# One product for sums and denominators, later weight preparation, and shared groups among the last attention turns

**Profiler page.** One profiled execution on the slowest core, in us unless ns is written; L12 is line 12 of the kernel. 1 busy time (PEld: TensorE's weight loads), 2 busy tenths in 40 slices (PEclk: granted clock), 3 DMA queues, 4 the chain that ended last, 5 costly groups with the idle time before them and its releaser, 6 DMA issues.

```text
span 504.4 us, 11243 instructions
## 1 busy us (share of the span) xinstructions
PE 378.6 (75%) x3226; PEld 275.9 (55%) x3227; DVE 285.9 (57%) x895; ACT 204.5 (41%) x535; POOL 257.0 (51%) x447
## 2 busy tenths in 40 slices
PE   2568898868997987676551666999999999998630
PEld 0445565536654655444331554787777777876520
DVE  4644666617975597865335352454444445444797
ACT  1124355535443454233212132566555555662210
POOL 0344233145568665575583561476767677774000
PEclk9979999959997899995655797999999999999985
DMA  8534333100011111121120265344444545411976
GB/s 269 170 94 140 117 94 93 25 6 21 22 32 55 68 46 47 49 102 65 63 87 35 84 236 174 113 144 149 141 129 146 162 138 166 151 52 25 323 235 249
DMA packets 35353, 56.95 MB, mean 113 GB/s; under 512 B 7081, under 2 KB 26352, under 8 KB 35312
## 3 DMA queue, kind: packets, MB, share of 16 engines
q1 hardware_dynamic: 28400, 38.60, 25.3%
q0 software_dynamic: 6912, 17.84, 9.4%
HBM read 32.33 MB, written 24.53 MB: 113 GB/s over the span
## 4 chain that ended last, share of the span: by engine, by line
PE 44%; DVE 18%; POOL 15%; issue 15%; DMA 4%; ACT 4%; SPq 1%; POOLq 0%; DVEq 0%; ACTq 0%
PE bank L1388 14%; POOL tokens_by_expert L555 7%; PE bank L1404 7%; PE bank L1378 4%; DVE rt L818 2%; PE bank L1202 2%; PE bank L1182 2%; PE bank L1312 2%; DVE mx L671 2%; PE bank L1138 2%; DMA w_f<-results_by_token 2%; POOL pw_out L487 2%; PE bank L1397 2%; DVE w_f L941 2%; DMA scratch<-in_wmod 1%
## 5 line engine op out<-in xcount | busy, mean ns | idle before, releaser
L583 POOL DMA_INDIRECT results_by_token<-scratch,isel x80 | 78.2, 977 | 49.7 <-DVE scratch L933 27.8
L1388 PE MATMUL bank<-w_f,qt 128*128 x320 | 85.2, 390 | 1.2 <-ACT qt L1096 0.7
L1096 ACT ACTIVATE qt<-bank,mod_cols 128x128 f32<-128x128 f32 x160 | 64.3, 453 | 53.0 <-PE bank L1378 52.4
L555 POOL DMA_INDIRECT tokens_by_expert<-zrow,idx x64 | 62.9, 983 | 37.1 <-DVE idx L757 21.5
L919 DVE TENSOR_TENSOR qt<-qt,bank 128x128 f32<-128x128 f32 x80 | 23.1, 288 | 79.2 <-ACT qt L1104 79.2
L1388 PEld LDWEIGHTS bank<-w_f,qt 128*128 128x128 f32 x320 | 55.7, 194 | 7.5 <-issue 2.2
L818 DVE RECIPROCAL rt<-bank 128x256 f32<-128x256 f32 x16 | 28.1, 1757 | 43.6 <-PE bank L1202 43.3
L1404 PE MATMUL bank<-w_f,qt 128*128 x160 | 47.9, 382 | 0.0
L1138 PE MATMUL bank<-cb_s 128*128 128x512 bf16 x120 | 40.5, 409 | 4.1 <-DVE mx L671 4.1
L671 DVE TENSOR_REDUCE mx<-bank 128x4 f32<-128x512 f32 x64 | 39.6, 680 | 3.0 <-PE bank L1162 3.0
L1378 PE MATMUL bank<-cf_s,xt 128*128 128x128 f32 x160 | 31.7, 283 | 11.9 <-issue 11.9
(11 more groups left out here) (194 smaller groups left out, 762.0 us busy)
## 6 DMA issues: line engine op xcount, KB each, us to landing
xt<-tokens_by_expert SPq DMA_DIRECT2D x80, 144.0 KB, 2.2
w_f<-results_by_token SPq DMA_DIRECT2D x16, 512.0 KB, 4.7
w_f<-in_wbig SPq DMA_DIRECT2D x16, 432.0 KB, 4.4
tokens_by_expert<-zpad SPq DMA_DIRECT2D x17, 144.0 KB
x_all<-in_x SPq DMA_DIRECT2D x16, 128.0 KB, 3.7
out<-x_all SPq DMA_DIRECT2D x16, 128.0 KB, 2.9
vv<-vv SPq DMA_DIRECT2D x31, 48.0 KB, 1.9
results_by_token<-scratch,isel POOLq DMA_INDIRECT x80
```

Of the source, the lines that this page charges most:

```text
L555: g.indirect_dma_start(out=z_dram, out_offset=bass.IndirectOffsetOnAxis(ap=idx[:, n, k:k + 1], axis=0), in_=zrow[:, n, :], in_offset=None) ...
L583: g.indirect_dma_start(out=y_dram, out_offset=bass.IndirectOffsetOnAxis(ap=isel[:, i:i + 1], axis=0), in_=fy[:, i % 4, :], in_offset=None, ...
L1096: a.activation(ht[:, i, k, :], banks[BK_FT + i][:, P * k:P * (k + 1)], ACT.Identity, bias=mod_cols[:, k:k + 1], scale=mod_cols[:, 2 + k:3 ...
L1388: last = mm(banks[BK_FG + i][:, 0:2 * F], ht[:, i, k, :], w_f[:, bass.ds(offs[0][t.d % UN] + (2 * GU + 2 * F * k), 2 * F)], start=(k == 0) ...
```

**Timings so far.**

| what | before |
|---|---|
| median of 3 runs | 511.04 us (507.31 to 511.17) |
| profiled execution, its own time and span | 506.49 us, 504.4 us |
| TensorE busy | 378.6 us (75%) |
| VectorE busy | 285.9 us (57%) |
| ScalarE busy | 204.5 us (41%) |
| GpSimd busy | 257.0 us (51%) |
| mean granted TensorE clock | 0.893 |
| scatters of token rows (L555) | 64, 983 ns each |

**Reference program.**

```python
mod = (silu(c) @ wmod)                      # sa, ca, ga, sb, cb, gb; ga and gb kept away from zero
h = layernorm(x) * (1 + ca) + sa
h = rmsnorm(h) * rms_w
q, k, v = h @ wq, h @ wk, h @ wv            # 16 heads on 4 key heads, head size 16, rope on q and k
mask = (qi >= ki) & (qi - ki <= 64)
attn = softmax(mask(q k^T / 4)) v
x = x + ga * (attn @ wo)
h = layernorm(x) * (1 + cb) + sb
w = route(h)                                # 16 experts, 4 per token, from the 2 best of 4 groups
routed = sum_e w[:, e] * ((silu(h @ g_e) * (h @ u_e)) @ d_e)        # F = 128
shared = (silu(h @ sg) * (h @ su)) @ sd                             # F = 256
x = x + gb * (routed + shared)
```

**Patch.** Sums and denominators come from one product: v's slot of 32 columns holds 16 values, a column of ones, and zeros. The result is copied, transposed so that tokens lie on partitions, divided there by the 16 denominators of each token, and transposed back for the projection, which moves behind the score pass. The shifts of the two layer norms and the rope addition go from GpSimd to VectorE. The weight loads take six turns instead of eight; gating of the down weights and their high and low split move to the ends of turns 7 to 11. The setup of the modulation gates moves from turn 1 to turns 2 and 3, and wo loads in one transfer instead of eight. Three of the four shared chunks now run ahead of the expert stage; two of them begin in turns 20 and 21.

```diff
-VW = 3 * HD
+VW = 2 * HD
-NCA = NC // 2
+NCA = 3
 # tensor engine, values(n)
                 for b2 in range(2):
-                    for den in range(2):
-                        for i2 in range(2):
-                            for g_ in range(NKV):
-                                to = banks[BK_C][SLOT * g_:SLOT * (g_ + 1), D * den:D * (den + 1)].rearrange("p (i q) -> p i q", q=P)
-                                c0 = HD - HD * i2
-                                w = ones_v[:, c0:c0 + SLOT] if den else vv[:, n % 3, 1 - b2, g_, c0:c0 + SLOT]
-                                p_ = pt[g_].rearrange("p (b i t q) -> p b i t q", b=2, i=2, t=2)[:, b2, :, i2, :]
-                                last = mm(to[:, :, BLK * b2:BLK * (b2 + 1)], w, p_, start=(i2 == 0), stop=(i2 == 1))
-                last.then_inc(s_od, 1)
+                    for g_ in range(NKV):
+                        to = banks[BK_C][SLOT * g_:SLOT * (g_ + 1), :].rearrange("p (i q) -> p i q", q=P)
+                        last = mm(to[:, :, BLK * b2:BLK * (b2 + 1)], vv[:, n % 3, 1 - b2, g_, :], pt[g_][:, D * b2:D * (b2 + 1)],
+                                  start=True, stop=True)
+                last.then_inc(s_pv, 1)
 # tensor engine, turn j
                 if live(n3):
                     max_pass(n3)
+                if j == NT + 4:
+                    gate_up(0)
+                if j == NT + 5:
+                    gate_up(2)
                 if live(n5):
-                    pe.wait_ge(s_at, n5 + 1)
-                    for k in range(KD):
-                        last = mm(banks[BK_C][:, 0:D], attnt[:, P * k:P * (k + 1)], wo_s[:, k, :], start=(k == 0), stop=(k == KD - 1))
-                    last.then_inc(s_wo, 1)
+                    pe.wait_ge(s_ot, n5 + 1)
+                    for i in range(NI):
+                        last = tr(banks[BK_C][:, P * i:P * (i + 1)], ot[:, P * i:P * (i + 1)], ident)
+                    last.then_inc(s_on, 1)
...
+                if live(n5):
+                    pe.wait_ge(s_at, n5 + 1)
+                    for k in range(KD):
+                        last = tr(banks[BK_C][:, P * k:P * (k + 1)], attn[:, P * k:P * (k + 1)], ident)
+                    last.then_inc(s_atr, 1)
...
                 if live(n4):
+                    score_mask(n4, 2)
                     score_mask(n4, 3)
                     score_pass(n4)
                 if live(n3):
                     pe.wait_ge(s_mxr, NKV * (n3 + 1))
                     tr(banks[BK_D][0:NH, 0:P], mx[:], ident).then_inc(s_mtr, 1)
+                if live(n5):
+                    pe.wait_ge(s_att, n5 + 1)
+                    for k in range(KD):
+                        last = mm(banks[BK_C][:, 0:D], attnt[:, P * k:P * (k + 1)], wo_s[:, k, :], start=(k == 0), stop=(k == KD - 1))
+                    last.then_inc(s_wo, 1)
...
+                if j == NT + 4:
+                    down(0)
+                if j == NT + 5:
+                    gate_up(3)
 # vector engine, turn j
                 if live(n5):
-                    v.reciprocal(rec, banks[BK_C][:, D:2 * D]).then_inc(s_rc, 1)
-                    v.tensor_tensor(attnt, banks[BK_C][:, 0:D], rec, ALU.mult).then_inc(s_at, 1)
+                    pv = banks[BK_C][:].rearrange("p (h d) -> p h d", h=NH)
+                    dve.wait_ge(s_on, n5 + 1)
+                    v.reciprocal(rden[:], pv[:, :, HD]).then_inc(s_rd, 1)
...
+                    v.tensor_tensor(attn.rearrange("p (h d) -> p h d", h=NH), pv[:, :, 0:HD], bc(rden[:], 2, HD), ALU.mult).then_inc(s_at, 1)
 # vector engine, setup
                 if j == 0:
                     setup_rows()
-                if j == 1:
-                    setup_copies()
+                    setup_weights()
+                if j == 3:
                     setup_rest()
 # GpSimd, turn j
-                if j == 9:
-                    pool.wait_ge(s_whi, 2)
-                    for at, n_, to in ((0, 2 * GU, 0), (DOWN0, 2 * D, 2 * GU)):
-                        g.tensor_tensor(ws_lo[:, to:to + n_], w_f[:, at:at + n_], ws_hi[:, to:to + n_].bitcast(F32),
-                                        ALU.subtract).then_inc(s_wlo, 1)
...
-                    g.tensor_tensor(qk_s[:, :, 0:HD], rope_a.rearrange("p (n d) -> p n d", d=HD),
-                                    rope_b.rearrange("p (n d) -> p n d", d=HD), ALU.add).then_inc(s_ro, 1)
...
+                for at, n_, to in {9: ((0, 2 * GU, 0),), 10: ((DOWN0, 2 * D, 2 * GU),)}.get(j, ()):
+                    pool.wait_ge(s_whi, j - 8)
+                    g.tensor_tensor(ws_lo[:, to:to + n_], w_f[:, at:at + n_], ws_hi[:, to:to + n_].bitcast(F32),
+                                    ALU.subtract).then_inc(s_wlo, 1)
 # tensor engine, after the turns
-            gate_up(0)
-            gate_up(1)
-            down(0)
-            pe.wait_ge(s_lgr, NT)
+            finish(0, 0)
+            down(2)
+            finish(0, 1)
+            gate_up(4)
+            pe.wait_ge(s_x1, NT)
             ranks(len(BATCHES) - 1, banks[BK_C][:, 0:HW])
...
```

More of the change, by code:

```diff
@@ L188, in build @@
         mt = sb("mt", [NH, P])
-        z, h, rec, attnt, ga_row, h32 = (rt[:, i, :] for i in (0, 1, 2, 3, 5, 6))
+        z, h, attn, attnt, ga_row, h32 = (rt[:, i, :] for i in (0, 1, 2, 3, 5, 6))
         ssq = tiny[:, 0:1]
@@ L235, in build @@
         s_ex = sem("probs_ready")
-        s_od = sem("sums_and_denominators")
-        s_rc = sem("denominators_inverted")
-        s_at = sem("attnt_ready")
+        s_pv = sem("weighted_values")
+        s_ot = sem("sums_copied")
+        s_on = sem("sums_transposed")
+        s_rd = sem("denominators_inverted")
+        s_at = sem("attn_ready")
+        s_atr = sem("attn_transposed")
+        s_att = sem("attnt_ready")
         s_wo = sem("attn_projected")
@@ L389, in _ @@
                 sp.dma_start(wmod_b[:, k, :], wmod[P * k:P * (k + 1), 2 * D:6 * D]).then_inc(s_wmod2, 16)
-            rows = wo.rearrange("(t i g d) n -> g i d t n", t=2, i=2, g=NKV)
-            for g_ in range(NKV):
-                for i in range(2):
-                    at = SLOT * g_ + HD * i
-                    sp.dma_start(wo_s[at:at + HD, :, :], rows[g_, i]).then_inc(s_small, 16)
+            sp.dma_start(wo_s[:], wo.rearrange("(k p) n -> p k n", p=P)).then_inc(s_small, 16)
             sp.dma_start(gw_s[:], gate_weight.rearrange("(k p) n -> p k n", p=P)).then_inc(s_small, 16)
@@ L416, in body @@
                         sp.dma_start(qt[row:row + 1, n % 3, :, :], mt[NKV * g_:NKV * (g_ + 1), :]).then_inc(s_md, 16)
-                if j < NT // 2:
-                    for i in (2 * j, 2 * j + 1):
+                if j < 6:
+                    for i in range(3 * j, min(3 * j + 3, NT)):
                         sp.dma_start(w_f[:, i * WCH:(i + 1) * WCH], wbig[i, :, :]).then_inc(s_wl, 16)
@@ L656, in setup_rest @@
                 chain(v.tensor_scalar(mod_cols[:, 2:4], mod_cols[:, 2:4], 1.0, None, ALU.add))
[L657 to L660, removed]
+                chain(gate(ga_row, attn, attnt, ga_row))
+                chain(gate(gb_row[:], attn, attnt, gb_row[:]))
+                chain(gate(mod_cols[:, 4:6], attn[:, 0:2], attnt[:, 0:2], mod_cols[:, 4:6]))
+                dve.wait_ge(s_small, 48)
                 chain(v.tensor_tensor(wo_s[:], wo_s[:], bc(ga_row, 1, KD), ALU.mult))
@@ L663, in setup_rest, with maxima @@
                 step[0] = 0
-            def maxima(n):
-                for g_ in range(NKV):
+            def maxima(n, groups):
+                for g_ in groups:
                     dve.wait_ge(s_sc, NKV * n + g_ + 1)
@@ L802, in low, with add_shared @@
                 v.tensor_tensor(a_lo[i], aa[i], a_hi[i].bitcast(F32), ALU.subtract).then_inc(s_alo, 1)
[L804 to L809, removed]
+            def add_shared(ci, pr):
+                dve.wait_ge(s_ytr, ci * 2 + pr + 1)
+                n = TPC * ci + 2 * pr
+                v.tensor_tensor(x_all[:, n:n + 2, :], banks[BK_YT][:].rearrange("p (t d) -> p t d", t=2),
+                                x_all[:, n:n + 2, :], ALU.add).then_inc(s_fin, 1)
             def body(j):
                 n1, n2, n3, n5, n6 = j - 1, j - 2, j - 3, j - 5, j - 6
[L813 to L817, removed]
-                    v.reciprocal(rec, banks[BK_C][:, D:2 * D]).then_inc(s_rc, 1)
-                    dve.wait_ge(s_rc, n5 + 1)
-                    if n5:
-                        dve.wait_ge(s_wo, n5)
-                    v.tensor_tensor(attnt, banks[BK_C][:, 0:D], rec, ALU.mult).then_inc(s_at, 1)
+                i = j % 2
+                if live(n1) or live(n6):
+                    dve.wait_ge(s_pow, j)
+                if live(n1):
+                    if n1 >= 2:
+                        dve.wait_ge(s_z, n1 - 1)
+                    v.scalar_tensor_tensor(nm[:, i, 0:1], mv[:, 0, n1 % 2, 0:1], -1.0, pw_out[:, i, 0:1], ALU.mult, ALU.mult).then_inc(s_nm1, 1)
+                if live(n6):
+                    if n6 >= 2:
+                        dve.wait_ge(s_z2, n6 - 1)
```

(173 more changed lines are left out.)

127 lines of the change are left out of this document (67 added, 60 removed).

**Predicted.** Attention turns run on all engines at once, with TensorE and VectorE carrying most. The terms summed to 31 us off, taken as 25 because some would land on the same waits: 486 us, between 466 and 504 us.

**After the run.** Change in run time: +3.5%.

| what | before | after |
|---|---|---|
| median | 511.1 us (507.3 to 519.2, 10 runs) | 527.3 us (526.5 to 531.7, 10 runs) |
| after over before | | 1.035, 95% interval 1.031 to 1.040 |
| profiled execution, its own time and span | 506.5 us, 504.4 us | 527.7 us, 525.9 us |
| mean granted TensorE clock | 0.893 | 0.836 |
| TensorE busy | 378.6 us | 409.1 us |

A forecast was written before the change was run, and what follows sets the result against it.

The forecast's parts named there:

- A turn gains 0.5 to 0.9 us from the single product and the small reciprocal: Attention turns where TensorE or VectorE binds: net 0.5 to 0.9 us less per turn, about 8 us over sixteen turns.
- the term of the product: Attention on TensorE: one product with a ones column needs a quarter of the columns, about 0.65 us in place of 2.6.
- Splitting the weight preparation over turns frees 7 us of turn 9: Turn 9, where the weight split holds up the chain: split over turns and put behind h, about 7 us go.
- Turns that wait for scatters gain less: Attention turns that wait for GpSimd's scatters: less than 0.5 to 0.9 us each, within about 8 us over sixteen turns.
- Setup moved to later turns saves 4 us: Weight setup that kept VectorE from 18.3 to 25.2 us moves to later turns: about 4 us saved.
- Shared groups in the holes save 8 us before the first expert tile: Shared groups fill TensorE's holes from 260 to 300 us: about 8 us off between last logits and first expert tile.
- One chunk less at the end saves 4 us: The end, VectorE busy 19.5 of 25 us: one group fewer saves perhaps 4 us, bounded by loads of results.
- The other side: the longer chain adds 2 us a turn, 518 us: Attention turns: longer in-order chain, late projection add 2 us to each of sixteen, about 518 us; slower by over 1%: 0.07.

**Why the prediction was wrong.**

It forecast 486 us, a gain of 25, and the kernel took 527.3 us, 3.5% more than before. The main cause is shown: the place that GpSimd's preparation of the weights (gating of the down weights, split into high and low halves) was given. Each turn of the attention pipeline opens with one inverse root on GpSimd, which gives the layer norms of two tiles their scales; a turn is counted here from one such root to the next. The change puts the preparation right ahead of the next root. The root comes late, and TensorE, which has less to do ahead of the normalised rows than before, waits there and in most turns then runs its products at a lower clock. With the preparation alone moved to GpSimd's idle time in the middle of the turn, the otherwise unchanged new kernel took 512.3 us (ratio to before 1.002, 0.999 to 1.006): 15.0 of the 16.2 us of loss. So the step that failed first is the one that booked this preparation as a gain of 7 us.

The gain that was forecast is then still missing. With the scatters moved to the middle of the turn as well the kernel took 499.1 us, and with the projection moved ahead of the score pass in addition 490.7 us (0.962, 0.953 to 0.971), near the 486 forecast. Not all of that is a loss that the change had caused: the scatters stood at the same place before, and what moving them would give the kernel before was not tried.

- **A turn gains 0.5 to 0.9 us from the single product and the small reciprocal.** Right in size where the inverse root is in time: turn 6 takes 10.88 us at the full clock against 11.73 us for the undisturbed turns 7 and 8 of the kernel before, and with the weight preparation alone moved to the middle of the turn, three turns running take 10.6 to 10.9. That is luck in part, for the term of the product was mis-sized. The trace has 16 matmuls of 256 columns for 64 of 128, half of the columns and not a quarter, and at the full clock the product takes 1.0 us instead of 1.9, not 0.65 instead of 2.6. The six transposes take 0.86 us of that back, so TensorE is busy for 10.33 us in such a turn against 10.47; what the turn gains is mostly waiting. Wrong as a sum, which was to be 8 us over sixteen turns: turns 10 to 17 grew from 112.5 to 135.5 us. Work saved on TensorE was priced as time saved, and the waits and the clock were put at nothing: in these eight turns TensorE waited 14.5 us for the rows of the second layer norm, against 5.1 before, and its clock was 0.72 instead of 0.94. With the product done three times over, the kernel took 529.6 us, within the noise of the 527.3 without: the work put back filled part of the waits.
- **Splitting the weight preparation over turns frees 7 us of turn 9.** Turn 9 did fall, from 19.1 to 13.2 us. But each piece of 2.36 us of gating, in the turns 7, 8, 10 and 11, and the split beside it, was put between the low half of h2 and the next inverse root, where GpSimd is on the path, and not into the 6.8 us of GpSimd's idle time earlier in the turn. In the kernel before the gating stood in that idle time. Turns 7 to 11 together went from 68.1 to 77.8 us; with this work alone moved to the middle of the turn they take 63.3, and the kernel 512.3, 15 less. The prediction had read that the work goes "behind h" and not what comes next on GpSimd.
- **Turns that wait for scatters gain less.** Turns 12 and 13, with scatters and little or no routing on VectorE, came out even (29.5 us before, 29.6 after), but turns 14 to 17 lost, from 57.6 to 69.0 us. Two scatters of about 1 us each stood ahead of the root before as well. With the scatters moved away too, the time fell from 512.3 to 499.1 us; turns 15 and 16, in which VectorE routes, fell only when the projection was moved ahead as well (16.5 and 18.2 us, then 14.6 and 15.6).
- **Setup moved to later turns saves 4 us.** No gain is seen by turn 7, which begins at 72.3 us after and 71.0 before; but in three of the edited kernels, with the same instructions up to there, it begins at 70.1, 75.1 and 75.7 us, so that 4 us can't be told from the spread of single executions. The setup that held VectorE from 18.3 to 25.2 us now holds it from 34.9 to 39.7 us, as the chain of waits after shows:

```profile
34.92 0.09 DVE mod_cols L645
...
38.99 0.70 DVE wo_s L650
```

- **Shared groups in the holes save 8 us before the first expert tile.** None were saved. From the last inverse root to that tile it is 42.6 us before and 43.4 after: a third chunk was fitted in for nothing, but the tile table, 23.5 us after that root before, comes after 28.1, and the stores of pad rows that follow it end last:

```profile
321.40 0.19 DVE tbi L755
...
321.67 1.27 SPq L427
...
331.87 2.16 DMA tokens_by_expert<-zpad
...
334.79 2.10 DMA xt<-tokens_by_expert
```

- **One chunk less at the end saves 4 us.** Right: 44.6 us from the last expert tile to the end before, 41.0 after.
- **The other side: the longer chain adds 2 us a turn, 518 us.** The direction and nearly the size came true, in the main by another mechanism. All steps of the chain are also in the kernels that took 512.3 and 499.1 us, and in turn 6, which takes 10.88. The late projection has a part in it: in the turns in which VectorE routes, x waits for it (VectorE idle for 4.7 us in turn 10), the routing follows, and the root after that; but the projection moved ahead alone made the kernel slower, 539.9 us, and gained 8.3 us only after GpSimd's work was out of the way. Even then turn 11, in which VectorE routes, takes 14.8 us against 11.8 before; whether the longer chain costs that stays open.

The clock is a cause and not only a sign: 20 useless transposes a turn, put where TensorE waits and making nothing earlier, took the kernel from 527.3 to 517.8 us and turns 10 to 17 from a clock of 0.72 to 0.88. How much of the 36.6 us between 527.3 and 490.7 is waiting and how much the clock can't be parted cleanly, since each prolongs the other.

The Trainium skill, "TensorE: Matmul & The Clock Gate", section "HAM oscillation — how this bites in real kernels", tells of loops in which a wait in every round makes TensorE start each round slow again, and the trace agrees (score pass 2.09 us against 1.15). The waits there are for DMA and take 3 to 5 us; here they were for other engines and shorter, 1.48 and 0.82 us in turn 8.

**What to carry to other kernels.**

In a software pipeline ask of every saved piece of work what its engine will do next: if it then waits for another engine, nothing is gained, and TensorE may lose its clock as well. Before work is moved to an engine with idle time, look where in its order the idle time lies; the same 2.36 us of gating cost nothing behind h and held up the whole turn ahead of the inverse root. When busy time rises although instructions were removed, read the granted clock by turn before anything else.

**What the hardware showed that was not expected.**

Holes of 1.48 and 0.82 us in a turn were followed by products at the lower of TensorE's two levels (1.2 instead of 2.4 GHz): turn 8 had a granted clock of 0.76, and its score pass took 2.09 us. The next turn, with a hole of 0.83 us only, ran at 1.00. With the hole filled with useless transposes turn 8 ran at 1.00. The kernel before shows the same once: in its turn 13 TensorE waited 3.06 us, the score pass took 2.09 us, and the clock was 0.63.

GpSimd slowed VectorE. In turn 10 after, on VectorE:

```profile
126.39 1.73 DVE L679 TENSOR_TENSOR r_bufs<-r_bufs,bias_s 128x64 f32<-128x64 f32 x1
128.16 1.17 DVE L683 TENSOR_TENSOR gtmp<-r_bufs 128x48 f32<-128x48 f32 x1
```

and on GpSimd at that time:

```profile
125.68 2.37 POOL L517 TENSOR_TENSOR w_f<-w_f,gb_row 128x1024 f32<-128x1024 f32 x1
128.01 1.26 POOL L522 TENSOR_TENSOR ws_lo<-w_f,ws_hi 128x512 fp32r<-128x512 f32 x1
```

The same two additions took 0.22 and 0.21 us in the kernel before, where GpSimd was idle beside them; here they end within 0.1 us of GpSimd's instructions, 2.5 us more in all on the way to the next inverse root. GpSimd's gating took as long as without them (2.37 us, and 2.36 in turn 7). The Trainium skill, "GPSIMD Engine Reference", section "1. Specifications", says that GpSimd shares its memory interfaces with VectorE and that they contend where a VectorE instruction has two operands in SBUF; both additions have, and the trace agrees.
